# Quantizing the FFN weights behind the heads of softmax attention instead of in a stage of its own

**Trace summary.** How to read it: one execution, slowest core, us unless ns; L and a number is a source line. 1 busy time by engine, 2 the same in 40 slices (tenths; PEclk the granted TensorE clock), 3 DMA queues, 4 the chain that set the end, 5 groups by cost and what they waited for, 6 DMA issues and landing times. The chain is left out here.

```text
span 14164.2 us, 116731 instructions; the slowest of 8 cores (14118.8 to 14164.2 us)
## 1 busy us (share of the span) xinstructions
PE 7540.7 (53%) x26108; PEld 3505.9 (25%) x26432; DVE 6059.8 (43%) x10909; ACT 2381.2 (17%) x5656; POOL 1031.7 (7%) x1780
## 2 busy tenths in 40 slices
PE   6772333333444344434443478887555656657777
PEld 3330111122333333333333311111112222222223
DVE  2217989733333333333333322222555666661111
ACT  1102333311111111111111122221111111110000
POOL 0201212100000000000000000000001222220000
PEclk9885555555555555555555555555557888888887
DMA  3314333200000000000000000001552111104443
GB/s 120 121 46 166 130 120 130 105 6 6 6 6 6 6 6 6 6 6 6 6 6 6 6 18 18 14 18 37 180 177 66 36 36 35 36 27 135 134 132 119
DMA packets 451957, 797.21 MB, mean 56 GB/s; under 512 B 137279, under 2 KB 334528, under 8 KB 420588
## 3 DMA queue, kind: packets, MB, share of 16 engines
q1 hardware_dynamic: 379628, 646.94, 13.9%
q0 software_dynamic: 71680, 142.79, 2.8%
HBM read 629.99 MB, written 159.45 MB: 56 GB/s over the span
## 5 line engine op out<-in xcount | busy, mean ns | idle before, releaser
L321 PE MATMUL ps<-REG_B,REG_A 128*128 128x512 bf16 x8012 | 2205.4, 433 | 813.2 <-DMA REG_B<-w2qt_s 337.9
L321 PE MATMUL ps<-REG_R 128*128 128x128 f32 (+1 forms) x5664 | 1410.6, 423 | 1116.6 <-ACT REG_R L321 716.5
L321 PEld LDWEIGHTS ps<-REG_R 128*128 128x128 f32 x5664 | 1278.3, 323 | 1249.6 <-issue 1248.0
L321 PEld LDWEIGHTS ps<-REG_B,REG_A 128*128 128x128 bf16 x8192 | 826.8, 107 | 2157.9 <-issue 1646.7
L321 DVE SCALAR_TENSOR_TENSOR REG_R<-ps,REG_R 128x512 fp32r<-128x512 f32 x896 | 619.3, 691 | 1383.8 <-PE ps L321 1309.9
L321 PE MATMUL ps<-t_eye_bf,REG_B 128*128 128x128 bf16 x2048 | 541.5, 265 | 1180.9 <-ACT REG_B L321 639.1
L321 ACT COPY REG_B<-ps 128x128 bf16<-128x128 bf16 (+1 forms) x2304 | 610.9, 265 | 1556.4 <-PE ps L321 782.6
L321 POOL DMA_DIRECT2D gqT_s<-t_bfa x1024 | 544.1, 538 | 4254.7 <-ACT t_bfa L321 4230.8
L321 ACT CAST REG_R<-ps 128x512 fp32r<-128x512 f32 (+1 forms) x1024 | 517.1, 505 | 1667.0 <-PE ps L321 1579.8
L321 PE MATMUL ps<-REG_B,t_ones_col_bf 1*128 1x512 bf16 x832 | 491.6, 599 | 397.4 <-DVE REG_B L321 378.4
L321 DVE RECIPROCAL t_w<-ps 128x512 f32<-128x512 f32 x192 | 643.9, 3353 | 90.7 <-PE ps L321 90.7
(11 more groups left out here) (116 smaller groups left out, 9086.0 us busy)
## 6 DMA issues: line engine op xcount, KB each, us to landing
t_w<-W SPq DMA_DIRECT2D x128, 1024.0 KB, 5.1
REG_B<-wobf_s SPq DMA_DIRECT2D x256, 512.0 KB, 3.5
REG_B<-w2qt_s SPq DMA_DIRECT2D x1024, 128.0 KB, 2.3
t_w<-x_in SPq DMA_DIRECT2D x32, 1024.0 KB, 4.9
w1qt_s<-REG_B POOLq DMA_DIRECT2D x256, 128.0 KB, 2.7
w2qt_s<-REG_B POOLq DMA_DIRECT2D x256, 128.0 KB, 2.6
gqT_s<-t_bfa POOLq DMA_DIRECT2D x1024, 32.0 KB, 1.7
REG_A<-gqT_s SPq DMA_DIRECT2D x256, 128.0 KB
```

Of the source, the lines that this page charges most:

```text
L321: ins = getattr(e, method)(*args, **kw)
```

**Starting point.**

- time, median of 2 runs: 14158.35 us (14131.1 to 14185.6)
- profiled execution: 14165.78 us, span of its slowest core 14164.2 us
- PE / PEld busy: 7540.7 us (53%) / 3505.9 us (25%)
- DVE busy: 6059.8 us (43%)
- ACT busy: 2381.2 us (17%)
- POOL busy: 1031.7 us (7%)
- mean granted TensorE clock, core 4: 0.614

**Computes.**

```python
k_raw = x @ Wk
q, k, v = softmax(heads(x @ Wq)), softmax(heads(k_raw)), heads(x @ Wv)   # 16 heads of 128
g = clip(log_sigmoid(heads(k_raw)) / 16)
o_lin = delta_rule_chunkwise(q, k, v, g) @ Wo       # linear attention
o_base = causal_softmax_attention(x, Wq, Wk, Wv) @ Wo
x = layernorm(x + 0.5 * o_lin + 0.5 * o_base)
# FFN, W1 [8192, 2048], W2 [2048, 8192]
h = mx_linear(mx_layernorm(x), W1)      # einsum(mx_quant(x), mx_quant(W))
h = mx_linear(gelu(h), W2)
x = layernorm(x + x_res + h)
# mx_quant: blocks of 32 along the contraction axis share one power-of-two scale;
# values are rounded to int8 in that scale
```

**Patch.** The weight block keeps only the cast of Wo. The 32 groups are emitted in the softmax attention loop, two behind each head. Their code differs in three points: a tile is quantized in two halves of 1024 columns, all transposes use PSUM bank 3, and the staging buffers lie elsewhere. The buffers of softmax attention move up by 10240 bytes to leave room for the quantized tiles, the causal mask is loaded behind linear attention, to another address, and one set of the heads' loads counts on another semaphore.

```diff
-    def t_dmaskv(): return vB(o_dmask, BF16, 2048)
+    def t_dmaskv(): return vB(32768, BF16, 2048)
...
-    for wg in range(KF // 4):
...
-                bk = banks[4 + wi % 2]
...
-    for wg in range(KD // 4):
-        for ch in range(NW2C):
...
-    em("sync", "dma_start",
-       out=t_dmaskv().rearrange("p (j f) -> p j f", f=512),
-       in_=dmask.rearrange("j p f -> p j f"), wait=gp_all(), inc=(ldc, 16))
...
-    o2 = 26624
+    o2 = 36864
...
+    em("sync", "dma_start",
+       out=t_dmaskv().rearrange("p (j f) -> p j f", f=512),
+       in_=dmask.rearrange("j p f -> p j f"),
+       wait=list(prev_head), inc=(ldc, 16))
...
-    lds2 = [ldh, ld0]
+    lds2 = [ldh, ldc]
...
+    def emit_wq_group(gi):
+        sset = gi % 2
+        wid = D if gi < NG1 else 2048
+        nh = max(1, wid // 1024)
+        qd = []
+        for wi in range(4):
+            b = wi % 2
+            buf = t_w0 if b == 0 else t_w1
...
+            em("sync", "dma_start", out=buf[:, 0:wid], in_=srcw,
+               wait=wbm[b], inc=(ldpp[b], 16))
+            dq = w2qd(4 * sset + wi)[:, 0:wid]
+            hw = wid // nh
+            for hf in range(nh):
+                quant_tile(buf[:, hf * hw:(hf + 1) * hw], hw,
+                           dq[:, hf * hw:(hf + 1) * hw], inc=(poo, 1),
+                           wait_src=[(ldpp[b], ldpp[b].n)] +
+                                    (setm[sset] if wi == 0 and hf == 0
+                                     else []),
+                           src_reads=(buf,))
+            wbm[b] = [(poo, poo.n)]
+            qd.append(dq)
+        qdone = poo.n
+        for k in range(wid // 128):
+            ab = k % 2
+            lane = gsl[ab]
+            for wi in range(4):
+                bk = banks[3]
+                em("tensor", "transpose", bk.apt(BF16),
+                   qd[wi][:, k * 128:(k + 1) * 128], t_eye_bf[:],
+                   wait=([(poo, qdone)] if (k == 0 and wi == 0) else []) +
+                        bk.free_at, inc=(mm, 1))
+                em("scalar", "copy",
+                   out=t_asmt2(ab)[:, wi * 128:(wi + 1) * 128],
+                   in_=bk.apt(BF16),
+                   wait=[(mm, mm.n)] + ([(lane, lane.n)]
+                                        if wi == 0 else []),
+                   inc=(sca, 1), reads=(), writes=(REG_B,))
+                bk.free_at = [(sca, sca.n)]
...
+            em("gpsimd", "dma_start", out=wdst, in_=t_asmt2(ab)[:, 0:512],
+               wait=[(sca, sca.n)], inc=(lane, 16))
+        setm[sset] = [(mm, mm.n)]
+    gq_done = 0
     for h in range(H):
...
         p2m[st_] = [(vec, vec.n), (sca, sca.n), (mm, mm.n)]
+        want = (h + 1) * NGQ // H
+        while gq_done < want:
+            emit_wq_group(gq_done)
+            gq_done += 1
```

More of the change, by code:

```diff
@@ L612, in build_program @@
            in_=dstc, wait=[(vec, vec.n)], inc=(gpl[b], 16))
-    setm = [[], []]
-    for wg in range(KF // 4):
[L615 to L636, removed]
-                bk = banks[4 + wi % 2]
[L638 to L652, removed]
@@ L653, in build_program @@
-    NW2C = DFF // 2048
-    wgi = 1
-    for wg in range(KD // 4):
-        for ch in range(NW2C):
[L657 to L698, removed]
@@ L705, in build_program @@
     GPB2 = gp_all()
-    em("sync", "dma_start",
-       out=t_dmaskv().rearrange("p (j f) -> p j f", f=512),
-       in_=dmask.rearrange("j p f -> p j f"), wait=gp_all(), inc=(ldc, 16))
-    DMLD = ldc.n
     prev_head = []
@@ L1025, in rowd2, with t_asmt2 @@
     def rowd2(st): return vB(o2 + st * 19456 + 16384, BF16, 512)
+    def t_asmt2(b=0):
+        return vB(75776 + b * 1024, BF16, 512)
+    em("sync", "dma_start",
+       out=t_dmaskv().rearrange("p (j f) -> p j f", f=512),
+       in_=dmask.rearrange("j p f -> p j f"),
+       wait=list(prev_head), inc=(ldc, 16))
+    DMLD = ldc.n
     p2m = [list(prev_head) + [(gpA, gpA.n)],
            list(prev_head) + [(gpA, gpA.n)]]
-    lds2 = [ldh, ld0]
+    lds2 = [ldh, ldc]
+    wbm = [list(prev_head), list(prev_head)]
@@ new lines, in build_program @@
+    setm = [[], []]
+    NW2C = DFF // 2048
+    NG1 = KF // 4
+    NGQ = NG1 + (KD // 4) * NW2C
+    def emit_wq_group(gi):
[6 more added lines that the diff above has]
+            buf = t_w0 if b == 0 else t_w1
+            if gi < NG1:
+                srcw = W1[(gi * 4 + wi) * 128:(gi * 4 + wi + 1) * 128, :]
+            else:
+                wg2, ch = divmod(gi - NG1, NW2C)
+                srcw = W2[(wg2 * 4 + wi) * 128:(wg2 * 4 + wi + 1) * 128,
+                          ch * 2048:(ch + 1) * 2048]
+            em("sync", "dma_start", out=buf[:, 0:wid], in_=srcw,
[28 more added lines that the diff above has]
+                bk.free_at = [(sca, sca.n)]
+            if gi < NG1:
+                wdst = w1qt_s[k * 128:(k + 1) * 128,
+                              gi * 512:(gi + 1) * 512]
+            else:
+                wg2, ch = divmod(gi - NG1, NW2C)
+                wdst = w2qt_s[ch * 2048 + k * 128:ch * 2048 + (k + 1) * 128,
+                              wg2 * 512:(wg2 + 1) * 512]
+            em("gpsimd", "dma_start", out=wdst, in_=t_asmt2(ab)[:, 0:512],
+               wait=[(sca, sca.n)], inc=(lane, 16))
+        setm[sset] = [(mm, mm.n)]
```

**Predicted.** The prediction had heads' matmuls and quantization take turns in softmax attention: 16 x (2 x 60 + 53) = 2768 us added, less 1660 us saved, plus 1108 us, giving 15270 us, range 15080 to 15440.

**Effect.** Run time went up by 8.4%.

The kernel with the change took 15381.15 us (median of 11 runs, 15335.03 to 15455.09) against 14202.07 us before (median of 10 runs, 14131.1 to 14265.36). The ratio is 1.0836, with a 95% interval of 1.0805 to 1.0867: 8% slower. The time lies in the forecast range.

A forecast was written before the change was run, and what follows sets the result against it.

The forecast's parts named there:

- the order of the queues: Softmax attention: quantization stands behind a head's last VectorE work, its transposes ahead of the next head's matmuls, so both take turns.
- The time added behind the heads: Softmax attention: each of 16 heads adds quantization of two groups and transposes of the second, 2768 us in all.
- The 15 us forecast for a tile in halves: Quantization behind the heads: a tile cut into halves of 1024 columns takes 15 us instead of 12.3, 60 us a group.
- the five wide operations: Quantizing a tile on VectorE: in halves of 1024 columns these cost about what they did.
- the small operations running twice: Quantizing a tile in halves: nine small VectorE operations, about 0.2 us each with a small gap before each, run twice.
- The transposes' 53 us: Behind each head: 64 transposes of the second group, each followed by its copy on one bank, take 53 us.
- A step: Group transposes on one bank: a transpose, then its copy, 0.41 + 0.41 us, against 0.36 us with two banks.
- The time saved where the old stage stood: Weight stage ahead of linear attention, 1120 to 2780 us: all 1660 us of its 32 groups go away there.
- the net loss: Whole kernel: 2768 us added in softmax attention, less 1660 us saved ahead of linear attention, plus 1108 us.
- The way to the other side: Both attention stages granted the full clock, kernel about 13570 us; faster by over 2% was given 0.03.
- The 600 us that the forecast gave for softmax attention: Softmax attention: time that would go if the stage were granted the full clock, 600 us.

**Why the prediction was right.**

The main cause: the change appends two groups to every head in queues that are worked off in order, so softmax attention and quantization take turns. Taking turns by itself gains nothing and costs nothing; the loss is what each turn leaves bare that the old stage didn't. Per head 277 us instead of 102 came to 2807 us more in softmax attention, against 1618 us saved where the old stage was. Of that loss of 1189 us, 16 x 52.3 = 837 us are the transposes of each head's second group, which nothing covers; with these put off behind the next head, and nothing else altered, the kernel took 14593.75 us instead of 15381.15. Another 16 x 8 x (15.2 - 12.3) = 371 us is the cutting of tiles in halves. With whole tiles alone the kernel took 15145.26 us, 236 us less: part of the 371 stayed, because a group's transposes through one bank (53.5 us) then outlast the next group's quantization (49 us). What is left, -19 us, is the old stage's own waits, gone with it (1618 - 128 x 12.3 = 44 us), against a remainder of 25 us behind the heads that wasn't taken apart.

Point by point:

- That the order of the queues would keep VectorE's idle time in softmax attention from use was right. With whole tiles, two banks and covered transposes at the new place the kernel took 14205.75 us, 0.998 of before; with six of a head's eight tiles and half of the transposes moved in between its query blocks it took 13544.26 us, 0.949. The Trainium skill, PSUM — Partial Sum Buffer, section "Engine vs sequencer instructions", says that VectorE's and ScalarE's queues are strictly first in, first out and that matmuls keep program order; the trace agrees, TensorE standing idle for 66.8 us ahead of a transpose while the next head's matmuls, queued behind it, did not pass it.
- The time added behind the heads, two groups' quantization and one group's transposes in each, was forecast as 16 x (120 + 53) = 2768 us and measured 2807. Quantizing two groups took 122 us and a group's transposes 52.3. The 15 us forecast for a tile in halves were close to the 15.2 measured, but partly by luck. The forecast had the five wide operations cost about what they did; from start to start they took 10.5 us a tile in halves against 9.5 us whole (the first of them 1211 ns for 1024 columns against 2277 for 2048). It had 2.7 us for the small operations running twice, and they added 2.2 us (2 x 2.34 us against 2.52). A whole tile taken from start to start is 12.05 us; the 12.3 are the old stage's mean with small waits in it.
- The transposes' 53 us also hide two small errors. A step was forecast at 0.82 us; it took 0.77 to 0.82, about 50 us a group, and waits for staging buffers, which the forecast didn't have, made up the rest.
- The Trainium skill, VectorE: DVE Perf Modes, section "The TRN2 errata — SBUF-src ops pay a fixed extra latency per instruction", gives (N + 151) / 0.96 ns for an fp32 tensor_tensor add. An estimate by it is 1224 ns for N = 1024 and 2291 ns for 2048. The traces agree, for the fp32 tensor_tensor that scales a tile: 1226 and 2292 ns. So two halves of this one operation take 2 x 1226 - 2292 = 160 ns more than one whole.
- The time saved where the old stage stood was forecast too large: 1660 us, and 1618 measured. The stretch taken for the old stage, from 1120 us on, still held 20 us of Wo's casts, which stay, and after the change linear attention began only at 1163 us. This and the 39 us above make up the 81 us by which the net loss was forecast too small (1108 against 1189 by the stages, 1179 by the medians). Another 44 us of the distance between 15270 and 15381 us are no part of the change: the forecast started from 14158.35 us, the median of two executions, and that of ten is 14202.07.
- The way to the other side, that both attention stages would be granted the full clock once the long stage ahead of them was gone, didn't come about. Linear attention ran at 0.50 from its start, TensorE busy for 2162 us against 2158 before, and softmax attention ran at 0.50 too. The 600 us that the forecast gave for softmax attention were half of TensorE's busy time in a window of 1450 us; the whole stage is 1630 us long and TensorE is busy for 1349 us of it, so half is 675 us.

**What to carry to other kernels.**

An engine's idle time in a stage can be used only by work that stands in its queue at that time. Appending a block of work behind each iteration makes the two take turns, however idle the engine was. Here the groups, with whole tiles and covered transposes, neither gained nor cost time when appended (0.998 of before), and the kernel took 661 us less when they were slipped in between the parts of an iteration. When moving a pipelined loop into another one, carry its overlap along: the second phase of an iteration's last group (here its transposes) has to run beneath the first phase of the next group, across the outer iteration, or it stands bare each time (787 us here).

**What else the runs showed of the hardware.**

TensorE was busy for 1349 of 1630 us in softmax attention (83%) and its granted clock still stayed at 0.50, 1.2 GHz, all through, in the kernel before. It stayed there in the kernel after the change, and in the one with tiles spread through the heads, where TensorE was busy for 1862 of 2540 us (73%). In Wo and FFN TensorE was busy for 63% of the time, and the clock was 0.77 to 0.78 on the average. What in the matmuls makes the difference was not tried. And the same projections, ahead of everything that was changed, were granted 0.74 on core 4 in one profiled execution and 0.85 in another (from 370 to 1055 us), and the next stage began 136 us later: a difference in that stage says nothing of a change behind it.
